# A transformer layer on one core: x in four transfers, unit 0 projected by batch, unit 1's high part ahead of the cross projections

**Trace summary.** How to read it: one execution, slowest core, us unless ns; L and a number is a source line. 1 busy time by engine, 2 the same in 40 slices (tenths; PEclk the granted TensorE clock), 3 DMA queues, 4 the chain that set the end, 5 groups by cost and what they waited for, 6 DMA issues and landing times.

```text
span 310.5 us, 5650 instructions
## 1 busy us (share of the span) xinstructions
PE 302.2 (97%) x1660; PEld 261.1 (84%) x1660; DVE 245.5 (79%) x835; ACT 211.6 (68%) x678; POOL 168.3 (54%) x169
## 2 busy tenths in 40 slices
PE   8999999999999999999999999999999999989992
PEld 6599999988888888888888888888888888878781
DVE  2867878989989898779788897878898888584483
ACT  3577777777788886676766575776756676768262
POOL 1866466758474676778685447435454351440132
PEclk9999999999999999999999999999999999999997
DMA  7561032124160212121101110011111000000002
GB/s 236 163 225 56 25 103 69 66 83 128 36 205 34 70 36 68 36 68 34 37 35 36 34 34 6 31 35 36 34 36 36 23 12 2 1 0 3 34 34 70
DMA packets 11006, 17.91 MB, mean 58 GB/s; under 512 B 1248, under 2 KB 3808, under 8 KB 10976
## 3 DMA queue, kind: packets, MB, share of 16 engines
q1 hardware_dynamic: 10544, 17.15, 17.4%
q10 hardware_dynamic: 432, 0.39, 0.4%
HBM read 16.49 MB, written 1.05 MB: 56 GB/s over the span
## 4 chain that ended last, share of the span: by engine, by line
PE 96%; DVE 2%; issue 0%; POOLq 0%; ACT 0%; POOL 0%
PE bank_y L323 15%; PE bank_q L323 13%; PE bank_v L323 13%; PE bank_k L323 13%; PE bank_o L450 7%; PE bank_s L420 7%; PE bank_s L418 5%; PE bank_o L452 5%; PE bank_o L435 2%; PE bank_o L436 2%; PE bank_v L522 1%; PE bank_v L555 1%; PE bank_v L339 1%; PE bank_v L487 1%; PE bank_q L348 1%; PE bank_v L559 1%
## 5 line engine op out<-in xcount | busy, mean ns | idle before, releaser
L1013 ACT ACTIVATE probs<-masked,nmin 128x128 f32<-128x128 f32 x128 | 50.4, 395 | 59.3 <-issue 30.1
L1237 POOL TENSOR_TENSOR qk_lo<-stage,qk_hi 128x512 fp32r<-128x512 f32 x31 | 39.9, 1286 | 79.2 <-ACT qk_hi L977 79.2
L741 DVE CUSTOM_DVE_ANT_0 masked<-bank_s,mask 64x128 f32<-64x128 f32 (+1 forms) x192 | 50.3, 287 | 1.4
L1253 POOL TENSOR_TENSOR qr<-rope 128x512 f32<-128x512 f32 x32 | 41.4, 1294 | 4.4 <-DVE rope L730 4.4
L1253 POOL TENSOR_TENSOR kr<-rope 128x512 f32<-128x512 f32 x32 | 41.4, 1295 | 1.7 <-DVE rope L730 1.7
L1023 ACT ACTIVATE probs<-probs,rinv 128x128 f32<-128x128 f32 x128 | 40.8, 390 | 0.7 <-DVE rinv L762 0.2
L726 DVE TENSOR_TENSOR rope<-bank_q,cosT 128x512 f32<-128x512 f32 x32 | 22.1, 691 | 17.0 <-PE bank_q L323 12.7
L420 PE MATMUL bank_s<-kr,qr 128*128 128x192 f32 x128 | 31.4, 327 | 0.0
L323 PE MATMUL bank_v<-v_hi,x_hi 128*128 128x512 f32 (+1 forms) x72 | 29.5, 410 | 0.0
L766 DVE TENSOR_TENSOR head_lo<-bank_o,head_hi 128x512 fp32r<-128x512 f32 x32 | 22.1, 692 | 8.6 <-ACT head_hi L1003 7.9
L323 PE MATMUL bank_q<-x_hi,qk_hi 128*128 128x512 f32 x60 | 26.1, 434 | 0.0
(11 more groups left out here) (231 smaller groups left out, 821.8 us busy)
## 6 DMA issues: line engine op xcount, KB each, us to landing
stage<-w_qk_dram SPq DMA_DIRECT2D x31, 256.0 KB, 2.9
stage<-w_v_dram SPq DMA_DIRECT2D x8, 256.0 KB, 2.9
stage<-w_o_dram SPq DMA_DIRECT2D x8, 256.0 KB, 3.0
acc<-x_T_dram SPq DMA_DIRECT2D x3, 512.0 KB, 5.3
rope<-x_T_dram SPq DMA_DIRECT2D x2, 256.0 KB, 4.2
acc<-ctx_T_dram SPq DMA_DIRECT2D x2, 256.0 KB, 5.0
out_dram<-acc SPq DMA_DIRECT2D x2, 256.0 KB, 3.3
ffn_w<-ffn_T_dram SPq DMA_DIRECT2D x1, 392.0 KB, 3.8
```

Source lines behind the costliest of these rows:

```text
L741: return dve.tensor_tensor_reduce(cols(masked[rows, b, o:o + S0]), scored, cols(mask[rows, o:o + S0]), -SCALE, 3e38, ALU.add, ALU.min, nmi ...
L1013: last = act.activation(probs[:, u % 2, b, o], masked[:, b, o], ACT.Exp, bias=nmin[:, b, c:c + 1], scale=-1.0, accum_out=rsum[:, 2 * b + c ...
L1237: pool.tensor_tensor(qk_part(qk_lo, u), staged(u % 2), qk_part(qk_hi, u).bitcast(F32), ALU.subtract).then_inc(lo_done[u % 2], 1)
L1253: pool.tensor_tensor(dst[:, u % 2, :], rope[:, n, :], rope[:, n + 1, :], ALU.add).then_inc(rotated, 1)
```

**Timings so far.**

- median of 3 (lowest, highest): 312.3 us (312.04, 312.42)
- the profiled execution's own time; its span: 312.63 us; 310.5 us
- PE busy: 302.2 us (97%), 1660 instructions
- VectorE (DVE) busy: 245.5 us (79%)
- ScalarE (ACT) busy: 211.6 us (68%)
- GpSimd (POOL) busy: 168.3 us (54%)
- the chain that ended last: PE 96%, DVE 2%
- x transfers, 256 KB each: issue to landing: 4.2 us, median
- cosine; sine table, 128 KB each: 4.7 us; 4.5 us

**Reference program.**

```python
def reference(x, ctx_1024, ...):
    x = _layernorm(x + _L0_attn_ref(x, L0_attn_w_qkv, L0_attn_w_o), axis=-1)
    x = _layernorm(x + _L0_xattn_ref(x, ctx_1024, L0_xattn_Wq, L0_xattn_bq, L0_xattn_Wk, L0_xattn_bk), axis=-1)
    x = _layernorm(x + _L0_ffn_ref(x, ...), axis=-1)

def _L0_attn_ref(x, w_qkv, w_o):
    qkv = jnp.einsum('bnd,ed->bne', x, w_qkv)
    q, k, v = ...                      # 16 heads each
    q, k = _rope(q, k, offset=0)       # q * cos + rotate_half(q) * sin
    ...                                # windowed softmax(q k) v, then w_o

def _L0_xattn_ref(teacher_logits, teacher_features, Wq, bq, Wk, bk):
    query = jnp.einsum('bnc,dc->bnd', teacher_features, Wq) + bq
    key = jnp.einsum('bnc,dc->bnd', teacher_features, Wk) + bk
    ...
```

**Change tried.** The two 256 KB transfers of the first half's x become four of 128 KB, batch 0 first, each with its own semaphore. The tables are issued from ScalarE's queue. Unit 0's projections go through batch 0 and then batch 1, in matmuls of 256 columns. The high-weight passes of unit 1's queries stand ahead of cross projections 0 and 1, its low-weight passes behind them. The engines that split x wait for both batches of their rows.

```diff
-            sp.dma_start(x_first[:, 0, :], x_T[:, 0, 0:PAIR]).then_inc(xT_in[0], 16)
-            sp.dma_start(x_first[:, 1, :], x_T[:, 1, 0:PAIR]).then_inc(xT_in[1], 16)
-            sp.dma_start(cosT[:, :], rope_cos).then_inc(cos_in, 16)
-            sp.dma_start(sinT[:, :], rope_sin).then_inc(sin_in, 16)
+            for b in range(2):
+                tokens = slice(b * SEQ, (b + 1) * SEQ)
+                for k in range(KT):
+                    sp.dma_start(x_first[:, k, tokens], x_T[:, k, tokens]).then_inc(xT_in[k][b], 16)
             load_qk(1)
...
                     pe.wait_ge(first_in[what], 16)
-                    for k in range(KT):
-                        pe.wait_ge(xT_in[k], 16)
-                        mm = pe.matmul(dst[:, :], raw[:, what, k, :], x_first[:, k, :],
-                                       start=(k == 0), stop=(k == KT - 1))
+                    for b in range(2):
+                        cols = slice(b * SEQ, (b + 1) * SEQ)
+                        for k in range(KT):
+                            pe.wait_ge(xT_in[k][b], 16)
+                            mm = pe.matmul(dst[:, cols], raw[:, what, k, :], x_first[:, k, cols],
+                                           start=(k == 0), stop=(k == KT - 1))
                     mm.then_inc(ready, 1)
...
-            def second_projection(what, dst, scaled, ready):
+            def second_projection(what, dst, scaled):
...
+            def second_projection_low(what, dst, ready):
                 pe.wait_ge(lo_done[1], 1)
...
             first_projections()
+            second_projection(0, bank_q, q_scaled)
             cross_project(0)
             cross_project(1)
-            second_projection(0, bank_q, q_scaled, q_ready)
+            second_projection_low(0, bank_q, q_ready)
             cross_project(2)
-            second_projection(1, bank_k, k_scaled, k_ready)
+            second_projection(1, bank_k, k_scaled)
+            second_projection_low(1, bank_k, k_ready)
             cross_project(3)
...
-                dve.wait_ge(xT_in[0], 16)
+                for b in range(2):
+                    dve.wait_ge(xT_in[0][b], 16)
...
+            act.dma_start(cosT[:, :], rope_cos).then_inc(cos_in, 16)
+            act.dma_start(sinT[:, :], rope_sin).then_inc(sin_in, 16)
             act.wait_ge(warmed, 1)
             act.activation(warm[:, 0:1], warm[:, 1:2], ACT.Exp)
-            act.wait_ge(xT_in[1], 16)
+            for b in range(2):
+                act.wait_ge(xT_in[1][b], 16)
```

More of the change, by code:

```diff
@@ L184, in build @@
             sem(n) for n in ("ctx_in", "xT2_in", "cos_in", "sin_in", "mask_in", "nat_in", "ffn_in"))
-        xT_in = [sem(f"xT_in{k}") for k in range(KT)]
+        xT_in = [[sem(f"xT_in{k}_{b}") for b in range(2)] for k in range(KT)]
         ctx2_in, first_in = sem("ctx2_in"), [sem(f"first_in{i}") for i in range(2)]
```

**Estimate beforehand.** TensorE was taken to bound the kernel; -0.5 us for earlier queries, +0.7 us for the new wait and 0.1 us for VectorE gave 0.3 us more, 312.6 us, between 311.8 and 313.3 us in 8 of 10 cases.

**Outcome.** The edit cost 0.69% of the run time.

| | before | after |
|---|---|---|
| median of 4 (lowest, highest) | 312.26 us (312.04, 312.42) | 314.38 us (313.82, 315.08) |
| ratio after / before, 95% interval | | 1.0069 (1.005 to 1.0089) |
| the profiled execution's time; its span | 312.63; 310.5 us | 315.08; 313.0 us |
| PE busy | 302.2 us | 301.9 us |
| DVE, ACT, POOL busy | 245.5, 211.6, 168.3 us | 245.6, 211.4, 168.2 us |

No engine has more to do; TensorE waits more. The profiled execution is the longest of the four (their spans are 313.0, 312.5, 312.1 and 311.8 us), so its trace shows somewhat more loss than the median.

What follows compares the result with a forecast made beforehand.

Steps and rivals of the forecast that it cites:

- the queries end 0.3 to 0.7 us earlier: Unit 0's queries on TensorE: four x pieces by batch remove a 0.72 us wait for the second x transfer.
- The wait for the rotation: TensorE ahead of unit 1's high part: 2.36 us to the rotation's end against 1.72 us of keys, about 0.7 us lost.
- VectorE's later split of x: VectorE splits x later because its rows end with the third piece; may take 0.1 us or so of the gain.
- the context no longer matters: Ahead of the cross projections: the context, which arrived just before its load at 8.58 us, was claimed to matter no more.
- the forecast gain of 0.5 us: The -0.5 us entered in the sum for unit 0's queries ending earlier on TensorE.
- moved work costs nothing: TensorE's first 15 us: gains or losses there reach the end nearly whole, while work only moved costs nothing.

**Why the prediction was wrong.**

The forecast was 312.6 us, hardly any change, with slower by over 0.2% held at 0.28. The time was 314.38 us, a ratio of 1.0069 (1.005 to 1.0089).

**Main cause.** In the opening, TensorE waits for x longer than it did, and then waits for VectorE besides: the first scores start 1.76 us later (16.96 against 15.20 us). A further 0.7 us is lost at a value projection near 26 us, and after 30 us it is as full as it was (268.39 against 268.40 us of 270). The fourth piece of x lands at 7.6 us where the second transfer had landed at 5.9 us, because the cosine and sine tables, now on ScalarE's queue, move beside it: with only the tables put back on SyncE's queue, the slowest piece took 3.4 us in place of 5.5 us and the kernel 313.18 us (ratio 1.0025). About as much comes from the new order: with only the old order put back it took 313.49 us (ratio 1.0035). By these ratios undoing the order gives back about 1.1 us of the 2.1 us, and undoing the tables about 1.4 us. By the intervals of the ratios I estimate that each of these differences is certain to about 0.7 us, so which of the two is larger is not shown. They don't add: with both undone the kernel took 312.94 us (ratio 1.0023), which again gives back 1.4 us. With the tables behind the four pieces, SyncE's queue holds six issues in place of four ahead of unit 1's weights and the context, and a wait for these is then the longest.

**The step that failed: "the queries end 0.3 to 0.7 us earlier".** They ended 0.87 us later (rotation from 8.43 us on, before from 7.56 us). The forecast took the landing of the pieces from that of the two large transfers, and left out of its sum that the diff also moves 256 KB of tables from behind x in one queue to beside it in another. The first pieces did come early enough. That was not what counted: the first product needs the last of them, and that one was issued at 2.10 us, after the cosine table (1.65 us) and together with the sine table (2.13 us). With the tables alone moved, and x still in two transfers, x landed 0.5 us later than in the kernel before and the kernel took 312.92 us; it is the two together, late pieces and tables beside them, that made it 1.7 us.

**The wait for the rotation, forecast at 0.7 us: right.** It was 0.8 us, from 9.88 us, where four passes of keys from 8.16 us end, to 10.67 us. The new order alone cost 1.15 us by the medians (313.37 against 312.22 us), 0.9 us by the ratio (1.0028) and 1.03 us in its trace at the first scores, of which 0.15 us came from unit 0 ending later in that execution. That this wait does not depend on when the queries end held as well, since VectorE's three operations start with them: from the first of them to the matmul that waits were 2.24 us with x late and 2.25 us with x as before. With x landing early another wait was longer.

**That VectorE's later split of x may take 0.1 us: no.** Its split began 0.87 us later (5.34 against 4.47 us), but VectorE then stood idle for 1.42 us ahead of the first rotation, as it had before, so nothing on TensorE waited for the split.

**That the context no longer matters: right for the changed kernel, where nothing waited for it.** But the forecast asked only what an early x does to TensorE and VectorE, and not when the next inputs land. In the kernel as changed, x was too late for this to show. With the tables put back behind the four pieces x did land early (5.5 us), but the two extra issues pushed unit 1's weights back from 2.57 to 3.53 us, and TensorE stood 0.98 us for them: the keys began 1.07 us earlier than before and the first scores 0.20 us later. With the order also undone it stood 1.03 us for the context and the kernel took 312.94 us (ratio 1.0023). So under this plan of transfers the forecast gain of 0.5 us is not to be had, because the next transfers take it back. The forecast had a row that points to this, the context landing just before its use at 8.58 us, and read it as harmless.

**That moved work costs nothing: right until 23 us.** In the profiled execution 0.7 us more was lost there. Value weights, 256 KB, took 4.2 us to land in place of 3.5 us, while the 512 KB of the second half's x were under way (6.6 us from issue to landing, before 5.3 us), and TensorE waited for a copy that stood behind their split. The profiled execution lies 0.7 us above the median. With the tables put back alone the same wait cost 0.38 us, about two thirds of the 0.58 us by which that trace is late; with the order undone alone it cost nothing. That it varies from execution to execution fits these numbers but was not tested.

Put into the kernel before one at a time, the three parts cost 1.15 us (order), 0.7 us (tables, 312.92 against 312.22 us) and 0.6 us (pieces and batches, 312.94 against 312.33 us), 2.45 us together by the medians and 2.1 us by the ratios. No part gains anything. That the sum comes near the 2.1 us of the whole is in part chance: the pieces alone lose their time at the context, for which nothing waits in the changed kernel. What remains open is a transfer plan under which unit 0's early end would count; none was tried.

**What to carry to other kernels.**

When a kernel's start is bound by transfers, follow the whole list of them and not only the one that is split: each added issue pushes every later one back (about 0.5 us each here), and bytes moved to a second queue can arrive at the expense of those on the first (here the last piece of x, 2.1 us later). A wait that is removed counts only up to the next arrival, so write down beside each stage the time when its own inputs land. Before independent work (here the cross projections) is taken from between a producer and its consumer, compare the time of what stays between (1.72 us) with the time that the other engine needs (2.36 us); the difference is the new wait.

**What the runs showed of the hardware that was not expected.**

Two queues are not two roads. The same four transfers of 128 KB, issued at the same times from one queue, landed after 3.4 and 3.5 us at the longest when the tables stood behind them on that queue, and after 5.5 and 5.7 us when two tables of 128 KB came from the other queue at the same time. The Trainium skill's page "DMA: Bandwidth & Descriptors", in "Issuing engines are not separate DMA queues", says that all these queues run on the same 16 DMA engines and interleave; the trace agrees, with the DMA engines 94% busy from 5 to 10 us here, and 96% in the kernel before. Nor were the tables faster for it as a whole: in the kernel after, the cosine table took 3.8 us to land (before 4.7 us), but the sine table 5.7 us (before 4.5 us), and in the run with x in two transfers the rotation waited 1.51 us and began only when the cosine table was there, at 7.8 us, though it had been issued at about the same time as in the kernel before: it took 6.2 us to land, before 4.7 us.

A transfer of half the size was not slower by itself: with the tables behind x on the same queue, pieces with rows of 1 KB in each partition landed in 2.6 to 3.5 us, and the transfers with rows of 2 KB in 3.7 and 4.7 us. The last of x was there at 5.5 us in pieces (2.1 + 3.4) and at 5.9 us in two transfers (1.2 + 4.7).
